# Taking the query-side memory denominators from TensorE's denominator matmul in a linear-memory attention kernel

## The chip, the cores and the metric

The kernel runs on one core of a Trainium2 chip, as one program. The metric is the device time in microseconds. The kernel before was run three times: 2118.65, 2120.23 and 2122.97 us, median 2120.23. Engines are named as in the profile: PE is TensorE (PEld its weight loads), DVE is VectorE, ACT is ScalarE, POOL is GpSimd, SP issues DMAs.

## The reference, cut to what matters

Input is one row of 8192 tokens of width 512. The first layer is attention with a compressive memory: 16 heads of 32 columns, and segments of 64 tokens processed in order. The memory M (32 x 32 for each head) and its normaliser z (32) are carried from segment to segment:

```python
sq = elu(q) + 1
denom_q = sum(sq * z[:, :, None, :], axis=-1, keepdims=True) + 1e-6
A_mem = (sq @ M) / denom_q
A_dot = softmax(mask(q @ k.T / sqrt(32))) @ v
A_s = beta * A_mem + (1 - beta) * A_dot
sk = elu(k) + 1
denom_k = sum(sk * z[:, :, None, :], axis=-1, keepdims=True) + 1e-6
V_prev = (sk @ M) / denom_k
M = M + sk.T @ (v - V_prev)
z = z + sum(sk, axis=-2)
out = A_s @ W_o.T
```

Ahead of it stands a layer norm, behind it a residual. The second layer picks 1/8 of the tokens by a router, runs a small attention and a feed-forward network on them, and writes them back. The change touches only the first layer.

## The kernel before

The attention layer takes blocks of 256 tokens (4 segments, 2 tiles of 128 tokens), so there are 32 blocks. It is software-pipelined: the function `half` (one for each engine, on DVE line 619, on PE line 898, on ACT line 400) processes the recurrence and the output of block m, and beside it the projections of block m + 1 (`stage1`) and the layer norm of block m + 2 (`ln`). A prologue ahead of the loop does the projections of block 0. The last `half` has no `stage1`, the last two have no `ln`. Each engine's order is the order in which its function is written; semaphores tie them together.

All matrices that come out of projections, transposes and denominators pass through two PSUM banks, `proj0` and `proj1`. The table `ORDER` (line 177) says which use follows which in each bank: bank 0 carries AST1, OUT1, KT0, KT1, V1, SK1, DEN, DNT, OUT0, and bank 1 QT0, QT1, AST0, V0, SK0, XT0, XT1. `take` makes PE wait until the previous use of the bank has been copied out, `got` makes the reader wait until the bank is full.

What the change and the prediction name:

- SQT and SKT: elu + 1 of the queries and keys, head columns in partitions, tokens in columns. DVE makes SQT of the next block before SKT (`sigma`, line 518).
- SK0, SK1 (`sk_rows`, PE line 767): four 128x128 transposes of SKT each; ACT copies the result (`sk_tile`).
- Z: the normaliser ahead of each of the four segments; `z_chain` (DVE line 524) sums it, copies it into column 32 of M (line 532) and spreads it into Zbd.
- DEN (`denominators`, PE line 775): Zbd times SKT, four matmuls of 256 columns, one for each group of 32 PSUM partitions. ACT copies the result into DT (`den_rows`, line 379), PE transposes DT (DNT, line 784), DVE adds 1e-6 and takes reciprocals into rden (lines 538 to 553). Those are the key-side denominators.
- memory (PE line 839): SQT times M for two segments. M has 33 columns for each group of heads, the last one z, so column 32 of the result is the query-side denominator.
- `memory_part` (DVE line 596): adds 1e-6 to that column, takes its reciprocal, multiplies by beta, and multiplies the 32 other columns by the result into T2. It runs twice in each half. POOL adds T1 and T2 into As, which is transposed (AST) and projected (OUT).
- T times M (`t_times_m`, PE line 827) and `m_next` (DVE line 577) advance M by one segment.
- `mask` (PE line 790) writes the causal mask into the score bank; it waits for T2 of the previous tile.

## Time and profile before

| | before |
|---|---|
| median of 3 runs | 2120.23 us |
| the profiled execution | 2120.23 us |
| its span, first to last instruction | 2118.5 us |
| PE busy | 1923.7 us (91%) |
| PEld busy | 1636.6 us (77%) |
| DVE busy | 1455.3 us (69%) |
| ACT busy | 872.1 us (41%) |
| POOL busy | 153.0 us (7%) |
| mean granted clock of PE | 0.967 |

The attention loop fills the span to about 1290 us; in it PE's busy share stands at nine tenths or more in nearly every slice and its clock is fully granted. The rest is the second layer. Busy PE time is a union of matmuls that are pipelined into each other, so a busy share near 1 says that something is always in flight, and not how densely.

A row of the timeline gives start, duration, engine, line, operation, output and inputs, the count, and in square brackets how long the engine had been idle just before and which instruction ended that. Rows of matmuls are merged: x8 with 0.64 means that eight records together took 0.64 us.

### The profile page before, as it was taken

How to read it: one execution, taken by the hardware profiler on the slowest of the kernel's cores; microseconds unless marked ns; L12 is line 12 of the kernel's file. 1: busy time of each engine (PE TensorE's matmuls, PEld its weight loads, DVE VectorE, ACT ScalarE, POOL GpSimd, SP SyncE). 2: the span in 40 equal slices, each digit the busy share in tenths (PEclk: the TensorE clock that was granted, in tenths of full speed). 3: DMA queues.
4: the chain of work that ended last, by engine and by line, in shares of the span. 5: the costliest groups of instructions: out<-in, count | busy, mean ns of one | idle time of the engine just before them, and what ended most of it. 6: DMA issues, size and time to landing. Idle time of an engine off the chain costs nothing. (4 is left out here: it accounts for less than half of the span.)

```text
span 2118.5 us, 72537 instructions
## 1 busy us (share of the span) xinstructions
PE 1923.7 (91%) x32380; PEld 1636.6 (77%) x32380; DVE 1455.3 (69%) x3667; ACT 872.1 (41%) x1504; POOL 153.0 (7%) x187
## 2 busy tenths in 40 slices
PE   4999999999999999999999995189899999987998
PEld 4888888888888888888888874168677777766897
DVE  6777677777777777777777764785677777776222
ACT  3443343443344343433433431135666666644110
POOL 1000000000000000000000000131000000000100
PEclk9999999999999999999999996599899999998999
DMA  3111111111111111111111112036100000005100
GB/s 125 33 33 58 38 33 53 43 33 58 38 33 58 38 44 50 35 53 43 33 53 43 33 38 86 19 120 199 60 11 11 18 14 11 1 2 162 48 11 20
DMA packets 61061, 100.35 MB, mean 47 GB/s; under 512 B 4608, under 2 KB 25104, under 8 KB 60752
## 3 DMA queue, kind: packets, MB, share of 16 engines
q1 hardware_dynamic: 54976, 76.56, 11.9%
q0 software_dynamic: 5776, 19.15, 2.9%
q8 instruction: 257, 4.21, 0.8%
q14 instruction: 52, 0.43, 0.1%
HBM read 51.13 MB, written 27.26 MB: 37 GB/s over the span
## 5 line engine op out<-in xcount | busy, mean ns | idle before, releaser
L331 POOL TENSOR_TENSOR As<-T 128x512 f32<-128x512 f32 x64 | 82.6, 1291 | 1202.7 <-DVE T L604 1202.7
L1873 DVE CUSTOM_DVE_ANT_0 Sm<-Sp,mc 128x1023 f32<-128x1023 f32 x128 | 155.7, 1217 | 15.0 <-PE Sp L1915 7.6
L1777 ACT ACTIVATE Sm<-Sm,mxs 128x1023 f32<-128x1023 f32 x128 | 147.0, 1149 | 36.9 <-DVE mxs L1875 36.7
L385 ACT ACTIVATE Pq<-Pq 128x1024 f32<-128x1024 f32 x64 | 68.0, 1062 | 147.1 <-DVE Pq L573 147.1
L1943 PE MATMUL Op<-PTs,V 128*32 128x128 f32 (+1 forms) x2048 | 125.8, 276 | 0.9 <-DVE PTs L1824 0.9
L1915 PE MATMUL Sp<-KS,QS 128*128 128x512 f32 x256 | 94.7, 452 | 31.4 <-DVE mxs L1875 31.4
L1943 PEld LDWEIGHTS Op<-PTs,V 128*32 128x32 f32 (+1 forms) x2048 | 108.2, 111 | 12.2 <-issue 10.7
L1824 DVE COPY PTs<-Tp 128x512 f32<-128x512 f32 x128 | 88.5, 692 | 41.3 <-PE Tp L1927 41.2
L365 ACT ACTIVATE QT<-proj 128x512 f32<-128x512 f32 x64 | 38.1, 596 | 188.2 <-PE proj L752 188.2
L349 ACT ACTIVATE DV<-proj 128x512 f32<-128x512 f32 x64 | 38.2, 597 | 177.4 <-PE proj L762 177.4
L2130 PE MATMUL hb<-xT,w1m 128*128 128x256 f32 x768 | 99.8, 288 | 9.7 <-DVE w1m L2186 7.0
L2130 PEld LDWEIGHTS hb<-xT,w1m 128*128 128x128 f32 x768 | 98.8, 197 | 12.7 <-issue 7.3
L1750 ACT ACTIVATE PTs<-Tp 128x512 f32<-128x512 f32 x128 | 76.1, 595 | 65.4 <-PE Tp L1923 64.5
L752 PE MATMUL proj<-xnT_high,wq_high 128*128 128x256 f32 x512 | 85.2, 289 | 16.0 <-DVE xnT_low L508 16.0
L570 DVE TENSOR_REDUCE mx<-S 128x16 f32<-128x1024 f32 x64 | 78.0, 1219 | 28.0 <-PE S L805 27.9
L2145 PE MATMUL yb<-w2m,gT 128*128 128x512 f32 x384 | 92.7, 391 | 0.0
L611 DVE TENSOR_TENSOR outt<-proj,xu 128x512 f32<-128x512 f32 x64 | 43.9, 686 | 68.8 <-PE proj L894 68.8
L752 PEld LDWEIGHTS proj<-xnT_high,wq_high 128*128 128x128 f32 x512 | 72.0, 190 | 20.7 <-issue 15.4
L752 PE MATMUL proj<-xnT_high,wk_high 128*128 128x256 f32 x512 | 87.4, 292 | 0.0
L1923 PEld LDWEIGHTS Tp<-ident,Sm 128*128 128x128 f32 x512 | 61.3, 141 | 30.2 <-ACT Sm L1777 10.7
L1923 PE MATMUL Tp<-ident,Sm 128*128 128x128 f32 x512 | 78.2, 275 | 6.9 <-ACT PTs L1750 6.9
L752 PE MATMUL proj<-xnT_high,wq_low 128*128 128x256 f32 x512 | 80.9, 280 | 0.0
(315 smaller groups left out, 4857.2 us busy)
## 6 DMA issues: line engine op xcount, KB each, us to landing
VS<-DV SPq DMA_DIRECT2D x64, 264.0 KB, 3.9
xin<-in_x SPq DMA_DIRECT2D x32, 512.0 KB, 5.2
out_rows<-outt SPq DMA_DIRECT2D x64, 256.0 KB, 2.0
mask_columns<-x1T SPq DMA_DIRECT2D x16, 512.0 KB
xs<-in_w SPq DMA_DIRECT2D x16, 512.0 KB, 4.7
QT<-in_wqT SPq DMA_DIRECT2D x1, 1024.0 KB, 11.0
KT<-in_wkT SPq DMA_DIRECT2D x1, 1024.0 KB, 13.2
SQT<-in_wvT SPq DMA_DIRECT2D x1, 1024.0 KB, 15.3
```

Of the source, the lines that this page charges most:

```text
L331: pool.tensor_tensor(As[:, :], T1[:, :], T2[:, :], ALU.add).then_inc(s_as, 1)
L570: link(dve.tensor_reduce(mx[:, :, :], s_half(a), AX.X, ALU.max))
L752: ins = pe.matmul(bank[:, g * BT:g * BT + BT], w[hw][:, c, o:o + P], xnT[hx][:, c, :], start=n + c == 0, stop=n == 2 and c == G - 1)
L1750: act.activation(PTs[:, h % 4, 0:4, :], Tp[0][:, :].rearrange("p (k q) -> p k q", k=4), ACT.Copy).then_inc(s_ta, 1)
L1777: act.activation(Sm[:, h % 4, 0:KC], Sm[:, h % 4, 0:KC], ACT.Exp, bias=mxs[:, h % 4, 1:2], accum_out=rsum[:, b, h:h + 1]).then_inc(s_e, 1)
L1824: dve.tensor_copy(PTs[:, h % 4, 4:8, :], Tp[1][:, :].rearrange("p (k q) -> p k q", k=4))\
L1873: link(dve.tensor_tensor_reduce(Sm[:, h % 4, 0:KC], Sp[h % 2][:, 0:KC], mc[:, b, 0:KC], 1.0, -3.0e38, ALU.add, ALU.max, mxs[:, h % 4, 0:1]))
L1915: ins = pe.matmul(Sp[h % 2][:, u * 512:u * 512 + 512], QS[:, h, :], KS[:, h, u * 512:u * 512 + 512], start=True, stop=True)
L1923: ins = pe.transpose(Tp[0][:, k * P:k * P + P], Sm[:, h % 4, k * P:k * P + P], ident[:, :])
L1943: ins = pe.matmul(Op[DK * j:DK * j + DK, 0:P], V[0:n, k, h * DK:h * DK + DK], PTs[0:n, j, k, :], start=k == 0, stop=k == Q - 1)
L2130: ins = pe.matmul(hb[n % 4][:, e * NT:e * NT + NT], w1[hw][:, c, f * P:f * P + P], xT[hx][:, c, :], start=m + c == 0, stop=m == 2 and c == ...
L2145: ins = pe.matmul(yb[(u % 2) * QU + q][:, :], gT[hg][:, n % 4, e, q * P:q * P + P], w2[hw][:, f, :], start=f + m == 0, stop=f == FC - 1 an ...
```

## The change

The query-side denominators are computed one block ahead, by the same matmul that makes the key-side ones. DEN now has eight matmuls, four with SKT and four with SQT as the moving operand, into columns 0 to 255 and 256 to 511 of the bank. DT, its copy, the additions of 1e-6 and the reciprocals cover both. DNT has four transposes instead of two. One more multiplication (in `reciprocals`) makes w2, the reciprocals times beta, for both tiles of the block. M loses its 33rd column and its second copy, the copy of Z into it goes, the memory matmuls write 32 columns, and `memory_part` is left with the one multiplication into T2. DEN waits for SQT of the next block; memory no longer waits for SQT. On PE the SK1 transposes now come ahead of the second memory matmuls of a half and not behind them.

```diff
--- before.py
+++ after.py
@@ -108,11 +108,10 @@
         Z = sb("Z", [P, 2, SEGS + 1, G])
 
         Zbd = sb("Zbd", [P, 2, G, 32])
-        DT = sb("DT", [P, BT])
-        den = sb("den", [P, 2, TILES * H])
-        rden = sb("rden", [P, 2, TILES * H])
-        dq = sb("dq", [P, J, G])
-        w2 = sb("w2", [P, J, G])
+        DT = sb("DT", [P, 512])
+        den = sb("den", [P, 2, 2 * TILES * H])
+        rden = sb("rden", [P, 2, 2 * TILES * H])
+        w2 = sb("w2", [P, 2, TILES, H])
 
         mx = sb("mx", [P, J, G])
         Pq = sb("Pq", [P, G, J, SEG])
@@ -126,7 +125,7 @@
         outt = sb("outt", [P, 2, D])
 
         NA = sb("NA", [P, 2, G, DK])
-        M = sb("M", [P, 2 * SEGS, G, VW])
+        M = sb("M", [P, SEGS, G, DK])
 
         proj = [ctx.enter_context(nc.psum_tensor(f"proj{i}", [P, 512], F32)) for i in range(2)]
         S = ctx.enter_context(nc.psum_tensor("S", [P, J, 512], F32))
@@ -378,7 +377,7 @@
 
             def den_rows(m):
                 bank, free = got(act, "DEN", m)
-                copy(DT[:, :], bank[:, 0:BT]).then_inc(free, 1)
+                copy(DT[:, :], bank[:, :]).then_inc(free, 1)
 
             def prob(m, a):
                 act.wait_ge(s_sub, m * 2 + (a + 1))
@@ -529,7 +528,6 @@
                 link(dve.tensor_copy(Z[:, pn, 0, :], Z[:, 1 - pn, SEGS, :]))
                 for s in range(SEGS):
                     link(dve.tensor_tensor(Z[:, pn, s + 1, :], Z[:, pn, s, :], ksum[:, :, s], ALU.add))
-                link(dve.tensor_copy(M[:, pn * SEGS:pn * SEGS + SEGS, :, DK], Z[:, pn, 0:SEGS, :]))
                 for g in range(G):
                     ins = dve.tensor_tensor(Zbd[:, pn, g, 0:SEGS * J].rearrange("p (s j) -> p s j", j=J),
                                             bc(Z[:, pn, 0:SEGS, g], J), bm(headmask[:, :], SEGS), ALU.mult)
@@ -538,19 +536,22 @@
             def denominators(m, n2, pn):
                 bank, free = got(dve, "DNT", m)
 
-                rows = bank[:, 0:BT].rearrange("p (a g c) -> p a g c", a=TILES, g=G)
-                dst = den[:, pn, :].rearrange("p (a g j) -> p a g j", a=TILES, g=G)
+                rows = bank[:, :].rearrange("p (q a g c) -> p q a g c", q=2, a=TILES, g=G)
+                dst = den[:, pn, :].rearrange("p (q a g j) -> p q a g j", q=2, a=TILES, g=G)
                 for a in range(TILES):
                     for b in range(2):
                         r = slice(b * SEG, b * SEG + SEG)
                         o = (2 * a + b) * J
-                        ins = dve.tensor_scalar(dst[r, a, :, :], rows[r, a, :, o:o + J], 1e-6, None, ALU.add)
+                        ins = dve.tensor_scalar(dst[r, :, a, :, :], rows[r, :, a, :, o:o + J], 1e-6, None, ALU.add)
                 ins.then_inc(free, 1)
                 moved(dve, "DNT", m)
 
             def reciprocals(pn):
 
+                N = 2 * TILES * H
                 link(dve.reciprocal(rden[:, pn, :], den[:, pn, :]))
+                link(dve.tensor_tensor(w2[:, pn, :, :], rden[:, pn, TILES * H:N].rearrange("p (a h) -> p a h", a=TILES),
+                                  betas[:, :].rearrange("p (o h) -> p o h", o=1).broadcast_to([P, TILES, H]), ALU.mult))
 
             def previous_values(m, pn):
 
@@ -576,10 +577,8 @@
 
             def m_next(m, sg):
                 b = sg % 2
-                o = (m % 2) * SEGS + sg
-                o_next = o + 1 if sg < SEGS - 1 else (1 - m % 2) * SEGS
                 dve.wait_ge(s_tm, m * SEGS + (sg + 1))
-                dve.tensor_tensor(M[:, o_next, :, 0:DK], AB[:, b, 0, :, 1, :], M[:, o, :, 0:DK],
+                dve.tensor_tensor(M[:, (sg + 1) % SEGS, :, :], AB[:, b, 0, :, 1, :], M[:, sg, :, :],
                                   ALU.add).then_inc(s_m, 1)
 
             def softmax_part(m, a):
@@ -596,14 +595,10 @@
             def memory_part(m, p, a):
 
                 dve.wait_ge(s_am, m * 2 + (a + 1))
-                R = S[:, :, (1 - a) * 256:(1 - a) * 256 + G * VW].rearrange("p j (g d) -> p j g d", g=G)
-                link(dve.tensor_scalar(dq[:, :, :].rearrange("p j (g o) -> p j g o", o=1), R[:, :, :, DK:VW], 1e-6, None,
-                                       ALU.add))
-                link(dve.reciprocal(dq[:, :, :], dq[:, :, :]))
-                link(dve.tensor_tensor(w2[:, :, :], dq[:, :, :], betas[:, :].rearrange("p (g j) -> p j g", j=J), ALU.mult))
-                dve.tensor_tensor(T2[:, :].rearrange("p (g j d) -> p j g d", g=G, j=J), R[:, :, :, 0:DK],
-                                  w2[:, :, :].rearrange("p j (g o) -> p j g o", o=1).broadcast_to([P, J, G, DK]),
-                                  ALU.mult).then_inc(s_t2, 1)
+                R = S[:, :, (1 - a) * 256:(1 - a) * 256 + G * DK].rearrange("p j (g d) -> p j g d", g=G)
+                dve.tensor_tensor(T2[:, :].rearrange("p (g j d) -> p j g d", g=G, j=J), R,
+                                  w2[:, p, a, :].rearrange("p (g j o) -> p j g o", j=J, o=1)
+                                  .broadcast_to([P, J, G, DK]), ALU.mult).then_inc(s_t2, 1)
 
             def out_rows(h, n, p, a):
                 bank, free = got(dve, f"OUT{a}", h)
@@ -774,16 +769,20 @@
 
             def denominators(m, n, pn):
                 pe.wait_ge(s_zbd, n + 1)
+                pe.wait_ge(s_sq, n * 2 + 2)
 
                 bank, full = take(pe, "DEN", m)
-                for g in range(G):
-                    ins = pe.matmul(bank[32 * g:32 * g + 32, 0:BT], Zbd[:, pn, g, :], SKT[:, g, :], start=True, stop=True)
+                for q in range(2):
+                    for g in range(G):
+                        rhs = SKT[:, g, :] if q == 0 else SQT[:, pn, g, :]
+                        ins = pe.matmul(bank[32 * g:32 * g + 32, q * BT:q * BT + BT], Zbd[:, pn, g, :], rhs,
+                                        start=True, stop=True)
                 ins.then_inc(full, 1)
 
             def den_transposes(m):
                 moved(pe, "DEN", m)
                 bank, full = take(pe, "DNT", m)
-                for c in range(TILES):
+                for c in range(4):
                     ins = pe.transpose(bank[:, c * P:c * P + P], DT[:, c * P:c * P + P], ident[:, :])
                 ins.then_inc(full, 1)
 
@@ -832,24 +831,22 @@
                 for g in range(G):
                     for j in range(J):
                         q = slice(DK * j, DK * j + DK)
-                        ins = pe.matmul(AB[q, b, 0, g, 1, :], NA[q, b, g, :], M[q, (m % 2) * SEGS + sg, g, 0:DK], start=False,
+                        ins = pe.matmul(AB[q, b, 0, g, 1, :], NA[q, b, g, :], M[q, sg, g, :], start=False,
                                         stop=g == G - 1, skip_group_check=True)
                 ins.then_inc(s_tm, 1)
 
             def memory(m, p, a):
 
-                if a == 0:
-                    pe.wait_ge(s_sq, m * 2 + 2)
                 pe.wait_ge(s_m, m * SEGS + 2 * a + 2)
                 pe.wait_ge(s_t1, m * 2 + a + 2)
                 for g in range(G):
-                    o = (1 - a) * 256 + g * VW
+                    o = (1 - a) * 256 + g * DK
                     for b in range(2):
                         t = a * P + b * SEG
                         for j in range(J):
                             q = slice(DK * j, DK * j + DK)
-                            ins = pe.matmul(S[b * SEG:b * SEG + SEG, j, o:o + VW], SQT[q, p, g, t:t + SEG],
-                                            M[q, p * SEGS + 2 * a + b, g, :], start=True, stop=True)
+                            ins = pe.matmul(S[b * SEG:b * SEG + SEG, j, o:o + DK], SQT[q, p, g, t:t + SEG],
+                                            M[q, 2 * a + b, g, :], start=True, stop=True)
                 ins.then_inc(s_am, 1)
 
             def p_transposes(m, a):
@@ -932,9 +929,8 @@
                     values(m, 1)
                 if stage1:
                     sk_rows(m, n2, 0)
+                    sk_rows(m, n2, 1)
                 memory(m, p, 1)
-                if stage1:
-                    sk_rows(m, n2, 1)
                 if ln:
                     x_transposes(m, m + 2, p, "XT", 0)
                 if stage1:
```

On PE, at the end of a half, from SK0 to DEN, before. proj is the shared bank (L772 SK0 and SK1, L734 XT0, L780 DEN, L835 T times M), S the score bank (L851 memory):

```order
L772 MATMUL proj<-ident,SKT 128x128 [waits s_free1,s_sk]
L772 MATMUL proj<-ident,SKT 128x128 x3
L851 MATMUL S<-M,SQT 64x33 [waits s_t1,s_m]
L851 MATMUL S<-M,SQT 64x33 x31
L772 MATMUL proj<-ident,SKT 128x128 [waits s_free0]
L772 MATMUL proj<-ident,SKT 128x128 x3
L734 MATMUL proj<-ident,xn 128x128 [waits s_free1,s_ln]
L734 MATMUL proj<-ident,xn 128x128 x3
L780 MATMUL proj<-SKT,Zbd 32x256 [waits s_free0,s_zbd]
L780 MATMUL proj<-SKT,Zbd 32x256 x3
L835 MATMUL AB<-M,NA 32x32 [waits s_na,s_m]
L835 MATMUL AB<-M,NA 32x32 x15
```

and the same place now (L767 SK0 and SK1, L848 memory, L729 XT0, L778 DEN):

```order
L767 MATMUL proj<-ident,SKT 128x128 [waits s_free1,s_sk]
L767 MATMUL proj<-ident,SKT 128x128 x3
L767 MATMUL proj<-ident,SKT 128x128 [waits s_free0]
L767 MATMUL proj<-ident,SKT 128x128 x3
L848 MATMUL S<-M,SQT 64x32 [waits s_t1,s_m]
L848 MATMUL S<-M,SQT 64x32 x31
L729 MATMUL proj<-ident,xn 128x128 [waits s_free1,s_ln]
L729 MATMUL proj<-ident,xn 128x128 x3
L778 MATMUL proj<-SKT,Zbd 32x256 [waits s_free0,s_sq,s_zbd]
L778 MATMUL proj<-SKT,Zbd 32x256 x3
L778 MATMUL proj<-SQT,Zbd 32x256 x4
```

The second SK transposes moved ahead of memory, their wait for bank 0 (s_free0) with them, and DEN has four more matmuls.

On DVE, from the second `memory_part` of a half to the low part of XT1, before:

```order
L600 TENSOR_SCALAR dq<-S 128x16 [waits s_am,s_xu]
L602 RECIPROCAL dq<-dq 128x16 [waits s_dve]
L603 TENSOR_TENSOR w<-dq,betas 128x16 [waits s_dve]
L604 TENSOR_TENSOR T<-S,w 128x4x4x32 [waits s_dve]
L508 TENSOR_TENSOR xnT_low<-proj,xnT_high 128x512 [waits s_xh,s_full1]
L582 TENSOR_TENSOR M<-AB,M 128x4x32 [waits s_tm]
L547 TENSOR_SCALAR den<-proj 64x16 [waits s_full0]
L547 TENSOR_SCALAR den<-proj 64x16 x3
L553 RECIPROCAL rden<-den 128x32 [waits s_free0]
L508 TENSOR_TENSOR xnT_low<-proj,xnT_high 128x512 [waits s_xh,s_full1,s_dve]
```

and now:

```order
L599 TENSOR_TENSOR T<-S,w 128x4x4x32 [waits s_am,s_xu]
L507 TENSOR_TENSOR xnT_low<-proj,xnT_high 128x512 [waits s_xh,s_full1]
L581 TENSOR_TENSOR M<-AB,M 128x128 [waits s_tm]
L545 TENSOR_SCALAR den<-proj 64x2x16 [waits s_full0]
L545 TENSOR_SCALAR den<-proj 64x2x16 x3
L552 RECIPROCAL rden<-den 128x64 [waits s_free0]
L553 TENSOR_TENSOR w<-rden,betas 128x32 [waits s_dve]
L507 TENSOR_TENSOR xnT_low<-proj,xnT_high 128x512 [waits s_xh,s_full1,s_dve]
```

The three small operations ahead of T are gone; the reciprocal is twice as wide, and one small multiplication stands between it and the low part of XT1 (L508 before, L507 now).

## Rows read from the trace of the kernel before

**Rows 1.** Busy us and (count) of PE, PEld, DVE, ACT, POOL; then clock, DMA.
```profile
799.57:838.53 38.96, 38.62 (x844) 33.24 (x844) 29.20 (x81) 15.56 (x27) 2.56 (x2) 1.00 0.15 44
```

**Rows 2.** Waits over 30 halves, 60 to 1241 us: total, times, longest.
```profile
PE proj L780 <- ACT SK L349: 10.2, 30, 0.3
...
PE S L805 <- issue: 3.5, 2, 2.4
```

**Rows 3.** Timeline of the end of one half.
```profile
828.71 0.60 PE L772 MATMUL proj<-ident,SKT 128*128 128x128 f32 x4
828.91 0.60 ACT L349 ACTIVATE DV<-proj 128x512 f32<-128x512 f32 x1 [3.85 <-PE proj L762]
...
829.24 0.86 PE L851 MATMUL S<-M,SQT 32*64 32x33 f32 x64
...
830.03 0.66 PE L772 MATMUL proj<-ident,SKT 128*128 128x128 f32 x4
...
830.52 0.60 PE L734 MATMUL proj<-ident,xn 128*128 128x128 f32 x4
...
830.73 0.60 ACT L349 ACTIVATE SK<-proj 128x512 f32<-128x512 f32 x1 [0.73 <-PE proj L772]
...
831.44 0.19 PEld L780 LDWEIGHTS proj<-SKT,Zbd 128*32 128x32 f32 x8 [0.55 <-issue]
831.47 0.64 PE L780 MATMUL proj<-SKT,Zbd 128*32 128x256 f32 x8 [0.34 <-ACT SK L349]
...
831.68 0.42 PE L780 MATMUL proj<-SKT,Zbd 128*32 128x256 f32 x4
...
832.04 0.45 PE L835 MATMUL AB<-M,NA 32*32 32x32 f32 x32
832.16 0.39 ACT L349 ACTIVATE DT<-proj 128x256 f32<-128x256 f32 x1 [0.35 <-PE proj L780]
...
832.42 0.39 PE L795 MATMUL S<-causal,identb 64*128 64x256 bf16 x4
...
832.74 0.44 PE L787 MATMUL proj<-ident,DT 128*128 128x128 f32 x2
...
833.11 1.06 PE L805 MATMUL S<-KT,QT 32*64 32x64 f32 x64
833.22 0.73 DVE L547 TENSOR_SCALAR den<-proj 64x16 f32<-64x16 f32 x4 [0.36 <-PE proj L787]
...
834.11 0.65 PE L734 MATMUL proj<-ident,xn 128*128 128x128 f32 x4
...
834.52 1.18 PE L894 MATMUL proj<-wo_high,AT_high 128*128 128x512 f32 x4
```

**Rows 4.** Timeline of the prologue.
```profile
46.08 0.60 PE L772 MATMUL proj<-ident,SKT 128*128 128x128 f32 x4
46.27 0.60 ACT L349 ACTIVATE DV<-proj 128x512 f32<-128x512 f32 x1 [2.20 <-PE proj L762]
...
46.92 0.66 PE L772 MATMUL proj<-ident,SKT 128*128 128x128 f32 x4 [0.25 <-ACT DV L349]
```

**Rows 5.** Timeline of the last block: the mask.
```profile
1279.48 0.61 PE L795 MATMUL S<-causal,identb 64*128 64x256 bf16 x4 [0.75 <-DVE T L604]
```

**Rows 6.** Groups by line and shape, 60 to 1241 us: busy, mean ns of one.
```profile
L349 ACT ACTIVATE SK<-proj 128x512 f32<-128x512 f32 x60 | 35.7, 594 | 21.9 <-PE proj L772 21.9
...
L780 PE MATMUL proj<-SKT,Zbd 128*32 128x256 f32 x240 | 19.2, 387 | 10.2 <-ACT SK L349 10.2
...
L602 DVE RECIPROCAL dq<-dq 128x16 f32<-128x16 f32 x60 | 15.2, 253 | 2.1
...
L603 DVE TENSOR_TENSOR w<-dq,betas 128x16 f32<-128x16 f32 x60 | 11.1, 186 | 2.1
...
L553 DVE RECIPROCAL rden<-den 128x32 f32<-128x32 f32 x30 | 10.6, 352 | 1.0
L600 DVE TENSOR_SCALAR dq<-S 128x16 f32<-128x16 f32 x60 | 10.5, 174 | 41.3 <-PE S L851 41.1
```

## The prediction

> **What bounds the kernel now.** I read the profile in five steps. First the busy times by stretch, for one half of the attention loop [rows 1]: in 38.96 us TensorE is busy 38.62 at the full clock (1.00), VectorE 29.20, ScalarE 15.56. A half is one pass over 256 tokens; 799.57 and 838.53 are the starts of the same output addition (the VectorE operation of L611) in two successive halves, so 38.96 us is the period. Second the waits over 30 halves [rows 2], since busy matmuls alone do not prove a bound. The only release by another engine that TensorE's matmuls wait for in every half is ScalarE's copy of the second SK bank ahead of the DEN matmuls: 10.2 us in 30 times, 0.34 us each. One other idle time (L805) is listed twice in the 30 halves, with no engine as its releaser, and none of that answer's rows has TensorE waiting for VectorE. Third the timeline of the end of one half [rows 3], where the change puts nearly all its TensorE work. Fourth the prologue [rows 4], which runs that work once with the two SK transposes next to each other. Fifth the short tail, where VectorE is on the path [rows 5].
>
> So in this loop the time is the stream of TensorE's instructions. Something taken from VectorE is worth nothing unless TensorE waits for it there; something added to TensorE, or a wait put into its stream, is paid in full.
>
> **The change part by part, in one half.** (a) The order of SK1 and the memory matmuls. Before, the SK0 transposes start at 828.71, memory at 829.24, SK1 at 830.03, XT0 at 830.52, DEN at 831.47 [rows 3]. After: SK0, SK1, memory, XT0, DEN. SK1 needs the bank of V1, which ScalarE copies at 828.91 for 0.60 us. Until now memory covered that. The prologue shows the uncovered case: SK0 at 46.08, the V1 copy at 46.27, SK1 at 46.92 [rows 4], a spacing of 0.84 us and a start 0.05 us after the copy's end. In the loop that makes SK1 start at 828.71 + 0.84 = 829.55. Memory then follows by the spacing 829.24 - 828.71 = 0.53 (830.08), XT0 by the spacing 830.03 - 829.24 = 0.79 (830.87), and DEN by 0.53 again, now with no wait: 831.40. SK1's own copy on ScalarE (0.60, started 0.70 after SK1: 830.25 to 830.85) is done by then. So the old wait of DEN is exchanged for a wait of SK1, and DEN starts at 831.40 instead of 831.47: -0.07 us. Ends: -0.15 if the wait is a little shorter, +0.15 if the copy's end takes as long to reach TensorE as that of SK1 does now (0.14: 831.33 to 831.47).
>
> (b) Four more matmuls in DEN, SQT against the same Zbd. The four of now are eight records of 0.64 us together, and the next operation starts 0.57 after the first of them [rows 3]. Four column groups run side by side, in two rounds: the second four records start at 831.68, 0.21 us after the first four [rows 3]. The new four matmuls are two more rounds, so I take +0.43 (832.04 for L835 becomes DEN + 1.00). The upper end is 0.64, another whole group with nothing of it overlapped. The lower end is 0.25, what the group of eight (0.64) lasts beyond one record of 0.387 [rows 6], if of the second group no more than that shows.
>
> (c) DT is copied 512 wide, not 256. ScalarE takes 0.39 at 832.16 now [rows 3]; its copies of 128x512 take 0.594 [rows 6]. The transposes DNT wait for this copy: 832.16 + 0.39 = 832.55, DNT's load after it at 832.74. Between DEN and DNT stand T-times-M (L835) and the mask (L795), 832.04 to about 832.64, and they now cover nearly all of the copy. They do not grow, so the 0.21 us by which the copy grows is paid: +0.21 (ends +0.10, if cover is left, and +0.25).
>
> (d) Two more transposes of 128x128. Four of them in a row take the spacing 834.52 - 834.11 = 0.41, so 0.10 each: +0.21. Below 0.15 or over 0.25 I see no reason for.
>
> (e) The matmuls of memory get 32 columns instead of 33. 64 records start within 0.79 us at 33 columns, 32 records of L835 within 832.42 - 832.04 = 0.38 at 32 columns [rows 3]: 12 ns a record in both, so what paces them is not the column. I take 0; -0.05 is the end if the column counts in full (1/33 of 2 x 0.79).
>
> (f) VectorE. It loses two chains of three small operations (0.174 + 0.253 + 0.186 = 0.61 us busy each [rows 6]) and the copy of Z into M (about 0.2, as the other small ones here). It gains the reciprocal of 64 instead of 32 elements (0.253 at 16 and 0.352 at 32 elements give 0.55 at 64: +0.20), one multiplication of 32 (+0.22, the 0.186 of 16 and a bit), and four additions with 16 more elements each (+0.07, an estimate from 0.174 to 0.186 for a whole small operation). Net 1.23 + 0.2 - 0.49 = 0.9 us less. Price in time: 0, as no TensorE instruction waits for it. What could become late there is the release of bank 0 after the DNT additions, needed by the output projection. Now they run from 833.22 for 0.73, the projection starts at 834.52 [rows 3]. Afterwards both shift by (a) to (d), the additions by 0.07 more, and the space of some 0.57 us holds. The new wait for SQT ahead of DEN costs nothing: VectorE makes that half of SQT before SKT, which DEN needed already. It sits in TensorE's queue, so all of TensorE would stand behind it; the cover is VectorE's order. What VectorE does after that, the low part of XT1 above all, waits for TensorE's XT1, which moves with the rest, so later margins stay.
>
> Sum of a half: -0.07 + 0.43 + 0.21 + 0.21 = +0.78. There are 32 blocks of 256 tokens; DEN runs once in the prologue and 31 times in the loop. 31 x 0.78 = +24.2 us. Prologue: (b) to (d) 0.85, and VectorE is on its path (the additions and reciprocals lie in its queue ahead of the low part of XT0, which TensorE's XT1 waits for), so another 0.4: +1.2. Tail: the mask waits for VectorE's product (0.75 [rows 5]); in the last block both chains of three are on the path, -2 x 0.7 (0.61 and the steps between), and the last DEN adds about 0.4 of VectorE: -1.0. Total +24.4 us. Span 2118.5 + 24.4 = 2142.9. The profiled execution took 2120.23, which is the median of the runs too, so 1.7 lies around the span: 2144.6 us.
>
> The Trainium skill bears on (b). Its page "TensorE: Matmul & The Clock Gate" (Part 3, The mechanism) lets a weight load overlap a running matmul only when the row group differs; all DEN matmuls use all rows, so by it the second group's loads would wait for the first group to end, 0.64 instead of 0.43, 6.5 us more in all. The trace speaks against it: the eight loads of now are over within 0.19 us of 831.44, while matmuls run from 831.47 on [rows 3].
>
> **Rivals.** A, *the added work is absorbed.* For it: the weight loads fill only 33.24 of 38.96 us [rows 1], so there are slots, and the waits of 0.34 us go. If the matmuls of DEN slip in beside others, what is left is (d) less (a), 0 to 0.14 us a half: 0 to +4 us, 2120 to 2124. Against it: memory, DEN, T-times-M and the mask start as soon as what is ahead has been issued, and DNT waits for a copy. The Trainium skill, in "Perfetto Trace Analysis" (Identifying the Most-Contended Engine), judges TensorE's headroom by the weight loads' busy share, here 85%, and not by that of the matmuls; followed to the end it is this rival.
>
> B, *VectorE paces the loop* (the other side). Its chains of tiny dependent operations would set the period and TensorE would only look busy. The net 0.9 us a half would come off, with the steps between the small operations some 1.15: 31 x 1.15 = 36 us, about 2085. It decides from the point where VectorE's lateness at some TensorE wait exceeds 0.78 us a half; smaller, it only cuts the loss. Against it: 29.20 of 38.96 busy and no such wait in 30 halves [rows 1, 2].
>
> C, *the new waits are longer.* DEN pays a whole group (0.64), SK1 waits to +0.15, the copy costs 0.25, and the DNT additions release bank 0 late: 0.64 + 0.15 + 0.25 + 0.25 = 1.3 us a half, +40 us: 2160. For it: every one of these is a hand-over between two engines at the narrowest part of the half.
>
> **How the numbers follow.** My forecast 0.75, A 0.09, B 0.06, C 0.10. All low ends together are -0.15 + 0.25 + 0.10 + 0.15 - 0.05 = 0.30 a half (+9 us, 2129), which would need every one of them; I let the range begin at 2133, 0.4 a half. At the top, 0.15 + 0.43 + 0.25 + 0.25 = 1.08 a half gives +33 us, 2153. Range 2133 to 2154. About 0.2%, 4 us, is what a measurement can tell here from no change: faster 0.06 (B), within 0.09 (A), slower 0.85 (the forecast and C).
>
> **What would show it.** The period between output additions 39.7 to 39.8 instead of 38.96. SK1 starting 0.84 after SK0 with a wait for ScalarE's V1 copy, and DEN's wait gone. DEN to T-times-M 1.00 instead of 0.57. DT's copy 0.60, DNT 1.9 after DEN instead of 1.27. Score matmuls 0.58 after DNT instead of 0.37. VectorE about 0.9 us less busy a half, and idle instead. I would be wrong if TensorE showed waits for VectorE after XT1 or ahead of the output projection, if DEN's second four cost a full 0.64, or if the period fell.

## The result and the profile after

The changed kernel takes 2153.64 us (median of 4 runs, 2151.97 to 2156.85), the kernel before beside it 2121.60 us. The ratio is 1.0154, with a 95% interval of 1.0137 to 1.0172: slower by 32 us, where 24.4 were forecast. The median lies at the upper edge of the forecast range (2154), and the profiled execution, 2154.18 us, just above it. Its span is 2152.2 us against 2118.5, so 33.7 us are to be found in the two traces.

The head of the page of the kernel after (busy us, share, instructions):

```profile
span 2152.2 us, 72985 instructions
...
PE 1952.0 (91%) x32700; PEld 1653.4 (77%) x32700; DVE 1426.0 (66%) x3475; ACT 882.0 (41%) x1504; POOL 152.4 (7%) x187
```

VectorE is 29 us less busy than before (1455.3), ScalarE 10 more, TensorE 28 more. One undisturbed half of it, between two output additions as in [rows 1]:

```profile
821.00:860.71 39.71, 39.36 (x854) 33.67 (x853) 28.27 (x74) 15.87 (x27) 2.57 (x2) 1.00 0.15 43
```

39.71 us instead of 38.96. VectorE has 28.27 busy us instead of 29.20, 0.93 less; 0.9 were forecast. The end of such a half, to be laid beside [rows 3] (L767 SK0 and SK1, L848 memory, L729 XT0, L778 DEN, L834 T times M, L794 mask, L786 DNT, L804 scores, L891 output projection):

```profile
850.05 0.60 PE L767 MATMUL proj<-ident,SKT 128*128 128x128 f32 x4
850.25 0.60 ACT L348 ACTIVATE DV<-proj 128x512 f32<-128x512 f32 x1 [3.84 <-PE proj L757]
...
850.90 0.66 PE L767 MATMUL proj<-ident,SKT 128*128 128x128 f32 x4 [0.25 <-ACT DV L348]
851.49 0.86 PE L848 MATMUL S<-M,SQT 32*64 32x32 f32 x64
...
852.28 0.66 PE L729 MATMUL proj<-ident,xn 128*128 128x128 f32 x4
852.45 0.69 DVE L599 TENSOR_TENSOR T<-S,w 128x512 f32<-128x512 f32 x1 [2.42 <-PE S L848]
852.86 0.64 PE L778 MATMUL proj<-SKT,Zbd 128*32 128x256 f32 x8
...
853.32 0.61 PE L778 MATMUL proj<-SQT,Zbd 128*32 128x256 f32 x8
...
853.87 0.45 PE L834 MATMUL AB<-M,NA 32*32 32x32 f32 x32
854.00 0.60 ACT L348 ACTIVATE DT<-proj 128x512 f32<-128x512 f32 x1 [0.43 <-PE proj L778]
854.25 0.39 PE L794 MATMUL S<-causal,identb 64*128 64x256 bf16 x4
...
854.74 0.63 PE L786 MATMUL proj<-ident,DT 128*128 128x128 f32 x4
855.30 1.06 PE L804 MATMUL S<-KT,QT 32*64 32x64 f32 x64
...
856.71 1.18 PE L891 MATMUL proj<-wo_high,AT_high 128*128 128x512 f32 x4
```

SK1 starts 0.85 after SK0 and waits for ScalarE's copy; memory still takes 0.79 to its successor; DEN starts without a wait; DEN to T-times-M is 1.01 us (0.57 before), DEN to DNT 1.88 (1.27), DNT to the scores 0.56 (0.37). Each of these distances was forecast within 0.06 us.

What was not forecast are rows of this kind, again in the timeline of the kernel after (all four are the scores at the end of a half; "x18" are the matmuls that remained):

```profile
131.00 0.72 PE L804 MATMUL S<-KT,QT 32*64 32x64 f32 x38 [0.18 <-issue]
...
291.49 0.68 PE L804 MATMUL S<-KT,QT 32*64 32x64 f32 x28 [0.50 <-issue]
...
452.54 0.50 PE L804 MATMUL S<-KT,QT 32*64 32x64 f32 x18 [1.30 <-issue]
...
614.32 0.34 PE L804 MATMUL S<-KT,QT 32*64 32x64 f32 x8 [2.48 <-issue]
```

In the middle of 64 matmuls that wait for nothing, TensorE has nothing to run for 0.2 to 2.5 us ("issue" is a wait for which the profile has no releaser). Before, this happened in two halves. I call them run-dry stalls. A long one costs twice. The stretch with the one at 614.32, and a part of it just behind the stall (the third number from the end is the granted clock):

```profile
610.00:654.00 44.00, 41.17 (x854) 34.92 (x852) 28.36 (x73) 15.81 (x28) 2.49 (x3) 0.96 0.13 39
615.46:618.88 3.42, 3.42 (x10) 2.62 (x9) 2.83 (x3) 0.42 (x1) 0.00 (x0) 0.50 0.02 5
```

The period there is 44.06 us, 4.3 more than a regular one: 2.48 us are the stall, and most of the rest is TensorE at half its clock from 615.46 to 618.88. The kernel before has such a place too: its longer stall (2.39 us, ending at 246.49) stands at the head of a stretch at a clock of 0.50, from 246.02 to 252.85, and that half takes 5.56 us too long. So its clock was not fully granted everywhere in the loop.

To sum them I took the start of ScalarE's copy into DT in each half, and the differences from one half to the next. Most periods of a kernel agree within 0.06 us ("regular"); what the others have above that is the stalls' cost. For the 30 periods from block 1 to block 31:

| kernel | regular period | 30 periods | above regular | halves with it |
|---|---|---|---|---|
| before | 38.97 | 1175.98 | 6.9 | 2 |
| after | 39.74 | 1204.51 | 12.3 | 12 |

So of the 33.7 us: 23.1 are the regular period (30 x 0.77), 5.4 are stalls, 2.9 are added ahead of block 1's copy (which starts at 86.22 before, 89.12 after), and 2.3 behind block 31's (856.3 and 858.6).

### The profile page after: what moved, and what is told of

Its sections match the earlier page's. It is cut to its first block and busy times, and to the rows that moved or that the text cites. A ratio compares the mean times of both kernels' runs of the same rounds, so it can differ in the third digit from the quotient of the medians.

```text
span 2152.2 us, 72985 instructions
## 1 busy us (share of the span) xinstructions
PE 1952.0 (91%) x32700; PEld 1653.4 (77%) x32700; DVE 1426.0 (66%) x3475; ACT 882.0 (41%) x1504; POOL 152.4 (7%) x187
## 5 line engine op out<-in xcount | busy, mean ns | idle before, releaser
L2126 PEld LDWEIGHTS hb<-xT,w1m 128*128 128x128 f32 x768 | 99.3, 198 | 12.6 <-issue 7.3
L599 DVE TENSOR_TENSOR T<-S,w 128x512 f32<-128x512 f32 x64 | 44.2, 691 | 81.0 <-PE S L848 80.9
L747 PEld LDWEIGHTS proj<-xnT_high,wq_high 128*128 128x128 f32 x512 | 72.5, 192 | 20.1 <-issue 15.2
```

Source lines behind the costliest of these rows:

```text
L747: ins = pe.matmul(bank[:, g * BT:g * BT + BT], w[hw][:, c, o:o + P], xnT[hx][:, c, :], start=n + c == 0, stop=n == 2 and c == G - 1)
L2126: ins = pe.matmul(hb[n % 4][:, e * NT:e * NT + NT], w1[hw][:, c, f * P:f * P + P], xT[hx][:, c, :], start=m + c == 0, stop=m == 2 and c == ...
```

## The experiments

The columns of the table above for all kernels, with the ratio to the kernel before as timed beside them:

| kernel | regular | 30 periods | above regular | halves | ratio (95%) |
|---|---|---|---|---|---|
| before | 38.97 | 1175.98 | 6.9 | 2 | 1 |
| after | 39.74 | 1204.51 | 12.3 | 12 | 1.0154 (1.0137 to 1.0172) |
| e1, after again | 39.74 | 1202.02 | 9.8 | 14 | 1.0143 (1.0110 to 1.0175) |
| e2, only SK1 ahead | 39.10 | 1195.14 | 22.1 | 15 | 1.0095 (1.0069 to 1.0120) |
| e3, after, SK1 behind | 39.69 | 1196.11 | 5.4 | 4 | 1.0118 (1.0093 to 1.0143) |
| e4, only VectorE's saving | 38.97 | 1171.65 | 2.6 | 1 | 0.9996 (0.9978 to 1.0014) |
| e8, (b) alone | 39.38 | 1188.35 | 7.0 | 3 | 1.0053 (1.0033 to 1.0073) |
| e9, (b) and (c) | 39.53 | 1192.78 | 6.9 | 3 | 1.0096 (1.0070 to 1.0122) |
| e5, (b), (c) and (d) | 39.75 | 1195.45 | 3.0 | 3 | 1.0105 (1.0079 to 1.0131) |
| e11, cuts, first place | 39.89 | 1204.17 | 7.5 | 9 | 1.0196 (1.0169 to 1.0222) |
| e12, cuts, second place | 39.88 | 1197.82 | 1.4 | 4 | 1.0108 (1.0082 to 1.0134) |
| e7, another order | 38.84 | 1168.46 | 3.3 | 4 | 0.9977 (0.9964 to 0.9991) |

The kernel before itself spread from 2110.8 to 2127.6 us in one set of 17 runs. Its regular period is the same to 0.01 us in e4, whose TensorE program is that of before, so the spread comes from elsewhere, the stalls among it. For steps of a tenth of a microsecond in a half, the regular period is the sharper measure, and the ratio the check on it.

**Are the stalls the program's or that execution's?**

> The changed kernel once more, unaltered, for a second trace. In the first trace the regular period of a half is 39.72 us (38.96 before), as forecast, but in 12 halves TensorE runs dry for 0.2 to 2.5 us amid a burst of short matmuls with no engine to wait for; before, that happened in 2 halves. Theory A (the place of these stalls is set by the program, the instruction stream running out at fixed instructions): the stalls stand in the same halves after the same matmuls again, about 12 of them, and the time is again about 1.5% over before. Theory B (chance of that one execution): other halves, and a number nearer to 2.

Measured: 2149.26 us. The timeline of e1, TensorE:

```profile
131.47 0.72 PE L804 MATMUL S<-KT,QT 32*64 32x64 f32 x38 [0.18 <-issue]
...
291.90 0.68 PE L804 MATMUL S<-KT,QT 32*64 32x64 f32 x28 [0.44 <-issue]
...
452.54 0.50 PE L804 MATMUL S<-KT,QT 32*64 32x64 f32 x18 [1.04 <-issue]
...
613.22 0.34 PE L804 MATMUL S<-KT,QT 32*64 32x64 f32 x8 [1.37 <-issue]
```

The same halves, after the same matmul, with other lengths. Theory A holds for the places; the lengths vary. The places have a pattern: 38, 28, 18, 8 matmuls remain in halves 4 apart. Ten matmuls with their loads are 20 instructions. From the first of them to the stall of the next half (171.83, 3 matmuls remain) it is 35 matmuls, 70 instructions. A place that comes every 256 instructions and moves on by 69 in a half (4 x 69 = 256 + 20) fits both. The page of the profile shows such pieces: before, the queue "instruction" of 257 packets and 4.21 MB moves 16.4 KB with each, and all 4.64 MB of both instruction queues for 72537 instructions are 64 bytes each, so a packet is 256 instructions. The Trainium skill, in "Runtime: NRT & Kernel Launch" (Instruction fetch mechanics), says that the instruction memory is refilled in blocks of 256 instructions by the engine's own queue, and that the fetch is hidden because instructions are issued more slowly than they arrive. The first half agrees with these rows; the second does not hold in this kernel's bursts, where the stalls of 0.2 to 2.5 us stand.

**What makes them more frequent: SK1's place, or the added instructions?**

```diff
                 if stage1:
                     sk_rows(m, n2, 0)
+                    sk_rows(m, n2, 1)
                 memory(m, p, 1)
-                if stage1:
-                    sk_rows(m, n2, 1)
```

> The kernel before with one part of the change: SK1's transposes ahead of the second memory matmuls of a half. By the prediction's step (a) the regular period falls by 0.07 us (38.96 to 38.89), 2 us over the loop, time 0.999 to 1.001 of before. Theory A: the wait for V1's copy now stands ahead of the burst from memory to the scores and no longer inside it (the 0.34 us wait of DEN goes), so the burst is issued faster and TensorE runs dry more often than in 2 halves: +2 to +8 us of stalls, and the time is 1.000 to 1.003 of before though the period is shorter. Rival: the stalls come from the added instructions alone, so here 2 or fewer, and the time is 0.999.

Measured: 2140.08 us, ratio 1.0095; 15 halves with stalls, 22.1 us. This kernel has the same TensorE instructions as the one before, only in another order. One line of its timeline:

```profile
130.53 0.34 PE L805 MATMUL S<-KT,QT 32*64 32x64 f32 x8 [1.80 <-issue]
```

Theory A's count holds, and more strongly than it expected. The period, though, did not fall by 0.07: it rose by 0.13. Its timeline at the end of an undisturbed half:

```profile
880.65 0.66 PE L734 MATMUL proj<-ident,xn 128*128 128x128 f32 x4
...
881.24 0.64 PE L780 MATMUL proj<-SKT,Zbd 128*32 128x256 f32 x8
...
881.55 0.69 DVE L604 TENSOR_TENSOR T<-S,w 128x512 f32<-128x512 f32 x1
881.81 0.45 PE L835 MATMUL AB<-M,NA 32*32 32x32 f32 x32
...
882.30 0.39 PE L795 MATMUL S<-causal,identb 64*128 64x256 bf16 x4
```

Two things are late. DEN comes 0.59 after XT0, where I had taken 0.53 from the neighbouring switch between large and small matmuls. And the mask, which waits for VectorE's product T, starts 0.49 after T-times-M instead of 0.38: T ends at 882.24. Memory starts 1.43 after SK0 (879.86 and 878.43) where it was 0.53, so it is later by 0.90 us, and VectorE's chain of three operations ahead of T has come onto the path, which in the kernel before it was not.

> The changed kernel with SK1's transposes put back behind the memory matmuls, all else as changed. By step (a) the period rises by 0.07 us (39.72 to 39.79), +2 us. Theory A (the wait inside the burst gave the instruction stream time): most of the 12 stalls go, -5 us or so, and the total is 1.011 to 1.013 of before, faster than the changed kernel by 2 to 4 us. Rival (the added instructions cause them): the stalls stay at about 12, and the total is 1.015 to 1.016.

 

Its diff is the reverse of the one above, on the changed kernel. Measured: 2144.74 us, ratio 1.0118. Stalls in 4 halves for 5.4 us instead of 12 or 14 for 12.3 and 9.8; the period is 39.69, not 39.79. So in both pairs, with the TensorE instructions of each pair the same, the order with SK1 ahead has three to seven times as many stalled halves. The rival (the added instructions cause them) falls: e3, e5, e8 and e9 have all or some of the added instructions and 3 or 4 stalled halves. What theory A says of the reason, that the wait of 0.34 us ahead of DEN gives the instruction stream the time that it lacks, is only argued so far.

**When the pieces arrive.** The traces hold the start and the length of every packet of a DMA queue, those of the queue "instruction" with the 16.4 KB pieces too, and they give another reason. The table has the last such packet ahead of three places, each the same matmul of the same half in both kernels:

| score matmuls left | kernel | memory starts | packet | that matmul starts | stall |
|---|---|---|---|---|---|
| 18 | after | 446.61 | 449.97 to 451.02 | 452.54 | 1.30 |
| 18 | e3 | 445.13 | 446.48 to 447.67 | 450.38 | none |
| 8 | after | 607.08 | 611.90 to 613.01 | 614.32 | 2.48 |
| 8 | e3 | 603.88 | 605.26 to 606.22 | 609.26 | none |
| 3 | after | 166.61 | 169.28 to 170.21 | 171.83 | 0.38 |
| 3 | e3 | 164.99 | 169.77 to 170.86 | 172.22 | 1.54 |

In the 30 periods of all twelve traces there are 67 run-dry stalls of more than 0.13 us, and each one ends 1.2 to 1.7 us after the end of such a packet. Beside a late packet run the kernel's own transfers, two of DV into VS and the load of xin. The end of the half with the stall at 614.32, from memory's start on, in the kernel after (last two numbers: share of the DMA engines, GB/s):

```profile
607.08:607.70 0.62, 0.62 (x63) 0.62 (x64) 0.00 (x0) 0.51 (x1) 0.00 (x0) 1.00 0.00 0
607.70:611.85 4.15, 4.04 (x142) 2.65 (x130) 2.45 (x8) 1.28 (x3) 1.27 (x1) 1.00 0.96 256
611.85:611.95 0.10, 0.00 (x0) 0.00 (x0) 0.10 (x1) 0.00 (x0) 0.00 (x0) 1.00 0.76 184
611.95:614.32 2.37, 0.00 (x0) 0.00 (x0) 0.63 (x2) 0.00 (x0) 0.00 (x0) 1.00 0.00 0
```

and of the same half in e3, where the packet (16.4 KB, which in 0.1 us is 164 GB/s) begins before the transfers:

```profile
603.88:605.20 1.32, 1.32 (x70) 1.28 (x70) 0.36 (x1) 0.75 (x2) 0.00 (x0) 1.00 0.00 0
605.20:605.30 0.10, 0.10 (x4) 0.10 (x2) 0.10 (x1) 0.00 (x0) 0.00 (x0) 1.00 0.60 164
605.40:609.26 3.86, 3.43 (x116) 2.23 (x118) 1.70 (x7) 1.65 (x3) 1.27 (x1) 1.00 0.89 229
```

The transfers begin 0.64 us after memory's start in every half with SK1 ahead, and 1.55 us after it in every half with SK1 behind, e7 below among them: SK1 ahead puts the run of short matmuls 0.9 us later beside the transfers. Of the instruction packets of the same periods, 584 began among transfers (a packet of their queue began in the microsecond before) and 66 of these were followed by a stall; 1844 began outside them, and 1 was. So the stalls wait for late packets, which is shown. That the transfers delay them fits all of these rows, but no run moves the transfers alone.

**Is VectorE's saving worth anything?**

```diff
-                link(dve.tensor_scalar(dq[:, :, :].rearrange("p j (g o) -> p j g o", o=1), R[:, :, :, DK:VW], 1e-6, None,
-                                       ALU.add))
-                link(dve.reciprocal(dq[:, :, :], dq[:, :, :]))
-                link(dve.tensor_tensor(w2[:, :, :], dq[:, :, :], betas[:, :].rearrange("p (g j) -> p j g", j=J), ALU.mult))
                 dve.tensor_tensor(T2[:, :].rearrange("p (g j d) -> p j g d", g=G, j=J), R[:, :, :, 0:DK],
-                                  w2[:, :, :].rearrange("p j (g o) -> p j g o", o=1).broadcast_to([P, J, G, DK]),
+                                  omb[:, :, :].rearrange("p j (g o) -> p j g o", o=1).broadcast_to([P, J, G, DK]),
```

> The kernel before with only VectorE's saving: the three small operations ahead of the product T2 are left out in both tiles (query-side denominators are not applied; a constant factor stands in their place), TensorE's program is word for word that of before. If TensorE's stream sets the pace (the prediction), the period stays at 38.96 and only the tail gains about 1.4 us: ratio 0.999 to 1.000. If VectorE's dependent chain set it (rival B of the prediction), the period falls by up to 1.4 us and the ratio is 0.98.

Measured: 2119.60 us, ratio 0.9996. The regular period is 38.97, unchanged. Rival B falls in the order of the kernel before: six operations less on VectorE in every half, and nothing comes off.

> The kernel before with only TensorE's and ScalarE's side of the change: eight DEN matmuls, the copy of 512, four DNT transposes; SK1 stays behind memory, and VectorE keeps all it had (33rd column, three small operations in each tile, narrow reciprocal). The second half of DNT's result is not used. It differs from the changed kernel with SK1 put back (ratio 1.0118, period 39.69) only in VectorE's 0.9 us a half. Prediction's view (VectorE's saving is worth nothing in the loop): period 39.69 to 39.75, ratio 1.011 to 1.014. Rival (VectorE's saving gave something back): period 39.9 or more, ratio 1.016 or more.

```diff
-                for g in range(G):
-                    ins = pe.matmul(bank[32 * g:32 * g + 32, 0:BT], Zbd[:, pn, g, :], SKT[:, g, :], start=True, stop=True)
+                for q in range(2):
+                    for g in range(G):
+                        rhs = SKT[:, g, :] if q == 0 else SQT[:, pn, g, :]
+                        ins = pe.matmul(bank[32 * g:32 * g + 32, q * BT:q * BT + BT], Zbd[:, pn, g, :], rhs,
+                                        start=True, stop=True)
...
-                copy(DT[:, :], bank[:, 0:BT]).then_inc(free, 1)
+                copy(DT[:, :], bank[:, :]).then_inc(free, 1)
...
-                for c in range(TILES):
+                for c in range(4):
                     ins = pe.transpose(bank[:, c * P:c * P + P], DT[:, c * P:c * P + P], ident[:, :])
```

Measured: 2142.60 us, ratio 1.0105, period 39.75. Beside e3 (39.69) this prices VectorE's whole part at 0.06 us a half.

**The three TensorE terms, one after the other.** e8 has only the first piece of that diff, e9 the first two, e5 all three.

> The kernel before with step (b) alone: eight DEN matmuls in place of four, nothing else (the second four results are not used; copy, transposes and VectorE as before). By the prediction the regular period rises by 0.43 us, 38.96 to 39.39 (the timeline of the changed kernel says 0.44: DEN to T-times-M 1.01 instead of 0.57). A price of a whole second group would be 39.6. Ratio 1.007 to 1.009 with stalls in 2 to 5 halves.

> The same with steps (b) and (c): eight DEN matmuls and DT copied 512 wide, DNT still two transposes. By the prediction the period rises by another 0.21 us, to 39.60 (the changed kernel shows 1.88 us from DEN to DNT; with (b) alone it would be 1.70). With the copy hidden after all it would stay at 39.4. The kernel with (b), (c) and (d) stands at 39.75, which leaves 0.15 for two transposes where 0.21 was predicted. Ratio 1.009 to 1.011.

Measured: 38.97, then 39.38 with (b), 39.53 with (c), 39.75 with (d): +0.41, +0.15, +0.22. The ratios (1.0053, 1.0096, 1.0105) rise in the same order but with other steps, as they hold the stalls as well. Why (c) is less than the 0.21 by which the copy grew is seen in the timeline of e8, with the narrow copy:

```profile
961.02 0.38 ACT L349 ACTIVATE DT<-proj 128x256 f32<-128x256 f32 x1 [0.78 <-PE proj L782]
961.28 0.39 PE L798 MATMUL S<-causal,identb 64*128 64x256 bf16 x4
...
961.60 0.44 PE L790 MATMUL proj<-ident,DT 128*128 128x128 f32 x2
961.97 1.06 PE L808 MATMUL S<-KT,QT 32*64 32x64 f32 x64
```

and of e9, with the wide one:

```profile
844.64 0.60 ACT L349 ACTIVATE DT<-proj 128x512 f32<-128x512 f32 x1 [0.78 <-PE proj L782]
844.90 0.39 PE L798 MATMUL S<-causal,identb 64*128 64x256 bf16 x4
...
845.38 0.41 PE L790 MATMUL proj<-ident,DT 128*128 128x128 f32 x2
845.72 0.93 PE L808 MATMUL S<-KT,QT 32*64 32x64 f32 x56
```

DNT comes 0.32 and 0.48 after the mask: 0.16 more. The narrow copy ended at 961.40, 0.20 ahead of DNT, so a little of its end had been covered.

**Moving the place of the stalls.** In e11 and e12, 34 of the 48 matmuls of 512 columns in each half are cut into two of 256, which makes 68 instructions more in a half; they differ from one another only in the cuts of the prologue.

```diff
-                        ins = pe.matmul(bank[:, :], xnT[hx][:, c, a * P:a * P + P], wv[hw][:, c, :],
-                                        start=n + c == 0, stop=n == 2 and c == G - 1)
+                        cut = 2 if m is not None else 4
+                        for e in range(cut):
+                            r = slice(e * 512 // cut, (e + 1) * 512 // cut)
+                            ins = pe.matmul(bank[:, r], xnT[hx][:, c, a * P:a * P + P], wv[hw][:, c, r],
+                                            start=n + c == 0, stop=n == 2 and c == G - 1, skip_group_check=True)
```

Against what the expectation of e11 says of them, they do not compute the same: what comes out of the cut products is off by about 3%. The likely place is that the two column ranges of a bank are started one inside the other, which is not shown. Their instructions and the times are what counts here.

> The changed kernel, same results and same order, with 34 of the 48 matmuls of 512 columns in each half cut into two of 256 columns, so each half has 68 more TensorE instructions (weight loads and matmuls), and with 96 more matmuls from cuts in the prologue. The stream time of the cut ones should stay (256 columns start every 0.117 us, 512 every 0.235). In the changed kernel the place of the stalls moves on by 69 instructions in each half, modulo 256; with 68 more it should move by one, and the cuts in the prologue put it at about 186 to 216 instructions after the start of the scores, outside the burst. Theory (stalls come where a 256-instruction piece of the program begins inside the burst of short matmuls): no stall in any half, period 39.72 to 39.8 throughout, 30 halves 1192 to 1195 us instead of 1202 to 1204.5, ratio to before 1.008 to 1.011, although the loop has 2108 more instructions. Rival (more instructions, more stalls): 12 stalls or more, ratio 1.015 or over.

> As the kernel above, the same 68 more TensorE instructions in each half, but with fewer cuts in the prologue (16 matmuls cut in two), so the place should be at about 90 to 120 instructions after the start of the scores, inside the burst. Theory: a stall of 0.5 to 1.5 us in every half, mean period 40.2 to 41.2, 30 halves 1206 to 1236 us, ratio to before 1.016 to 1.03. Rival: no difference from the kernel above beyond 2 us of the prologue.

Measured: the two came out the other way round, 2163.61 us (some 12.6 of them from the longer prologue: block 0's copy starts at 62.25 instead of 49.60) and 2144.77. The timelines say why. e11:

```profile
423.39 1.03 PE L811 MATMUL S<-KT,QT 32*64 32x64 f32 x60 [0.66 <-issue]
...
745.35 0.95 PE L811 MATMUL S<-KT,QT 32*64 32x64 f32 x56 [0.79 <-issue]
...
1148.16 0.87 PE L811 MATMUL S<-KT,QT 32*64 32x64 f32 x51 [0.80 <-issue]
```

e12:

```profile
94.93 0.75 PE L897 MATMUL proj<-wo_low,AT_high 128*128 128x256 f32 x5 [0.57 <-issue]
...
175.34 0.63 PE L897 MATMUL proj<-wo_low,AT_high 128*128 128x256 f32 x4 [0.34 <-issue]
...
255.62 0.50 PE L897 MATMUL proj<-wo_low,AT_high 128*128 128x256 f32 x3 [0.23 <-issue]
```

I had the starting place wrong, for both kernels by about the same number of instructions (some 60 to 70 too early; I did not find the miscount). What the theory says of the motion holds: with 68 more instructions in a half the place no longer jumps but creeps, in e12 by one matmul in two halves, and in e11 by 9 in 18 halves. That is one instruction in each half, 69 less 68. In e12 the place begins in the output projection and leaves the short matmuls behind: four stalled halves, 1.4 us, though each half has 68 instructions more than the changed kernel (9.8 and 12.3 us). So the number of instructions is not what costs, but where a piece begins. Not every piece that begins in the scores stalls: e11 stalls in 9 halves, in the early ones not at all. Its packets sort them: in the 9 halves the packet begins 2.16 to 2.61 us after memory's start, well inside the transfers (which begin 0.65 after it), and in the 21 others 0.40 to 1.31 us after it.

**A version that beats both.**

```diff
+                t_times_m(m, 3)
                 if stage1:
                     denominators(m, n, pn)
-                t_times_m(m, 3)
                 if stage1:
                     mask(m + 1, 0)
+                    scores(pn, 0, 0)
                     den_transposes(m)
-                    scores(pn, 0, 0)
                     scores(pn, 0, 1)
```

> A version meant to beat both: the kernel before, with T-times-M of the fourth segment ahead of DEN, which fills DEN's wait for SK1's copy, and the first scores ahead of DNT, which cover DT's copy; nothing computed otherwise. Regular period: -0.4 for DEN's wait, -0.1 for DNT's, +0.15 for one more switch between full and small matmuls: 38.6 instead of 38.96, 11 us over the loop. Theory A (waits inside the burst give the instruction stream time): with them gone stalls appear in more halves, +10 to +20 us, and the ratio is 1.000 to 1.004. Rival (the stalls of the reordered kernel had another cause): the stalls stay at 2, ratio 0.994 to 0.996.

Measured: 2115.13 us (12 runs), ratio 0.9977 with 0.9964 to 0.9991, so 5 us, 0.2%, faster than before. The period falls to 38.84, by 0.13 and not by 0.35: splitting the scores around DNT puts two more switches between small and large matmuls into the stream, and its timeline shows their price, scores to DNT 0.63 and again scores to XT1 0.62, where both halves of the scores together took 1.00:

```profile
828.44 0.39 PE L795 MATMUL S<-causal,identb 64*128 64x256 bf16 x4
...
828.76 0.69 PE L805 MATMUL S<-KT,QT 32*64 32x64 f32 x32
...
829.39 0.44 PE L787 MATMUL proj<-ident,DT 128*128 128x128 f32 x2
829.76 0.69 PE L805 MATMUL S<-KT,QT 32*64 32x64 f32 x32
...
830.38 0.66 PE L734 MATMUL proj<-ident,xn 128*128 128x128 f32 x4
```

Stalls did not grow in cost (4 halves, 3.3 us), against theory A: here too DEN's wait is gone. So a kernel without the small pause can stall as little as the one before. The place of the transfers fits: in e7 they begin 1.55 us after memory's start, as before.

## Why the prediction was right or wrong

**What bounds the loop**: right. e4 takes VectorE's share away and the period stays.

**(a) The order of SK1 and memory**: wrong, and this is the step that failed. It was summed at -0.07 us a half, and nothing in the sum stood for idle times that no engine releases, though [rows 2] listed two of 3.5 us in all and the prediction names them. The wait for V1's copy is as foretold (0.85 from SK0 to SK1), but the following switches cost 0.58 and 0.59 instead of 0.53, which makes DEN start 0.05 later than before and not 0.07 earlier. On the kernel before the order alone costs 0.13 in the regular period, as VectorE's product then holds up the mask by 0.11; the wait moved into memory's place made memory's reader late, and I had followed only TensorE's and ScalarE's waits. Above all, the step took the stream of instructions as given: the order brought more run-dry stalls, 15.2 us more in e2 than before, as with it the kernel's DMA transfers begin 0.64 us after memory's start and not 1.55, and instruction packets that begin among the transfers come late. In the changed kernel the order is worth 0.05 us a half (39.74 against 39.69) and 4.4 to 6.9 us of stalls, together 6 to 8 us. The miss in the medians is 32.0 less 24.4, 7.6. In the two spans it is 9.3: 5.4 of stalls, 0.9 in the prologue, 3.3 in the tail, and -0.3 in the 30 regular periods.

**(b) DEN's second four**: right, 0.41 for 0.43. The weight loads of the second four do not wait for the first group: DEN to T-times-M is 1.01 us, where the rule of the Trainium skill quoted in the prediction ("TensorE: Matmul & The Clock Gate", Part 3) gave 1.21.

**(c) The copy**: 0.15 for 0.21, mis-sized by the cover it still had. **(d) The transposes**: 0.22 for 0.21. **(e) 32 columns for 33**: 0.79 us for memory in both, right.

**(f) VectorE**: its saving, 0.93 us a half, was right, and its worth in the loop is nothing in the old order (e4), and 0.06 us once DEN and DNT have grown (e5 against e3). In the new order it keeps the mask from being held up, 0.1 us a half by the rows (mask 0.38 after T-times-M in the changed kernel, 0.49 in e2). So the two parts of the change that I priced apart belong together.

**The sum of a half**: 0.77 for 0.78, by luck. The steps as measured are 0.05 for (a), 0.41, 0.15 and 0.22 for (b) to (d), and -0.06 for VectorE's part (39.75 in e5, 39.69 in e3). Only (a) came out higher than forecast by much, and (c) and VectorE's part made up for it.

**Prologue and tail**: up to block 1's copy 2.9 us for 2.0. Up to there the two traces of the changed kernel agree (89.12 and 89.60), so nearly 1 us was missing in the forecast of the prologue. The tail was forecast at -1.0; it is +2.3 in the first trace and -2.5 in e1 (2145.4 less 1291.62 is 853.8, before 856.3), the same program. One execution cannot bear a statement of 1 us about it, and I leave it open.

The rivals: A (absorbed) fell with e8, B (VectorE) with e4, C (longer waits between engines) came true in no step; what the loop takes above the forecast is in stalls that no engine releases.

## What to carry to other kernels

Where one engine's stream sets the pace, price a change by what it puts into that stream, and value savings on the others at nothing, but look again at them wherever a reordering makes their input later. A run of many tiny instructions has a limit of its own that no busy share shows: look in the waits for "issue" in the middle of a group that waits for nothing, and count in how many periods it stands. Then look at what transfers the kernel runs beside that place, for a reordering that moves the run against them can cost more than it saves. And take the period of a loop from all its turns and not from one: the one I read was a regular one and told me nothing of the other twelve.

## What the runs showed of the hardware

- TensorE ran out of instructions for 0.2 to 2.5 us at places that the program fixes: every 256 instructions, as the places in halves 4 apart (20 instructions on) and the creeping by one with 68 more show. The lengths differ from one execution to the next (1.30 and 1.04, 2.48 and 1.37 us).
- Each of the 67 stalls ended 1.2 to 1.7 us after the end of a packet of 16.4 KB of the queue "instruction". Of 584 such packets that began among other transfers 66 were followed by a stall, of 1844 others 1.
- A stall of 2.48 us was followed by 3.4 us at a granted clock of 0.50, with output projections at half the pace (four matmuls of 512 columns in 1.91 instead of 1.07 us), and cost 4.3 us in all. The same place with a stall of 1.37 us (e1) kept the full clock and cost 1.6 us.
- A group of score matmuls split in two by transposes took 0.25 us more (0.63 + 0.62 - 1.00 in e7), which is 0.13 us for each of its two ends.
